# First stage of a fused attention and FFN kernel: block normalisation moved from ScalarE and TensorE to GpSimd, on a transposed copy of the tokens

**Profiler page.** How to read it: one execution, slowest core, us unless ns; L and a number is a source line. 1 busy time by engine, 2 the same in 40 slices (tenths; PEclk the granted TensorE clock), 3 DMA queues, 4 the chain that set the end, 5 groups by cost and what they waited for, 6 DMA issues and landing times.

```text
span 1450.9 us, 23787 instructions
## 1 busy us (share of the span) xinstructions
PE 1395.1 (96%) x7120; PEld 875.1 (60%) x7120; DVE 997.7 (69%) x1588; ACT 797.2 (55%) x1444; POOL 981.2 (68%) x446
## 2 busy tenths in 40 slices
PE   6999999989999999999999999999999699999996
PEld 5887888864455445554455544554454268888885
DVE  5444433777777767777677777777676958878784
ACT  5323222115677766677777767777677544444442
POOL 0000000006999998999999999999899738888883
PEclk9999999989999999999999999999999899999998
DMA  7477454737568766768777866876776024544430
GB/s 276 158 195 264 174 183 150 200 136 153 116 153 186 166 151 154 169 149 179 163 161 165 184 151 147 179 168 150 168 200 136 10 75 123 136 119 134 126 102 37
DMA packets 124969, 222.96 MB, mean 154 GB/s; under 512 B 16197, under 2 KB 67013, under 8 KB 117189
## 3 DMA queue, kind: packets, MB, share of 16 engines
q1 hardware_dynamic: 116232, 158.79, 38.9%
q0 software_dynamic: 8640, 62.92, 21.3%
HBM read 98.92 MB, written 59.24 MB: 109 GB/s over the span
## 4 chain that ended last, share of the span: by engine, by line
PE 65%; DMA 5%; DVE 5%; issue 1%; POOL 0%; SPq 0%; ACT 0%; POOLq 0%; DVEq 0%; ACTq 0%
PE a_s L1108 17%; PE a_o L1120 15%; PE m_pm L612 14%; PE a_s L77 9%; PE a_o L77 4%; PE m_pm L77 3%; DMA m_q<-m_c_lo 2%; DMA a_acc_p<-a_probs 1%; PE a_s L1144 1%; DVE s_w_lo L728 1%; DMA den_d<-a_den 1%; DVE m_nmax L627 1%; PE m_pm L1633 1%; DMA a_den_c<-den_d 1%; DVE s_ag L728 0%
## 5 line engine op out<-in xcount | busy, mean ns | idle before, releaser
L627 DVE TENSOR_REDUCE m_nmax<-m_pm 128x1 f32<-128x1024 f32 x512 | 603.0, 1217 | 195.8 <-PE m_pm L612 193.4
L1034 ACT ACTIVATE a_probs<-a_s 128x512 f32<-128x512 f32 x960 | 525.5, 598 | 205.0 <-PE a_s L1108 186.7
L1108 PE MATMUL a_s<-m_q,m_k 98*128 98x512 f32 x960 | 370.6, 427 | 8.1 <-DVE a_ones L1094 4.3
L1108 PEld LDWEIGHTS a_s<-m_q,m_k 98*128 98x128 f32 x960 | 182.0, 190 | 246.6 <-ACT a_probs L1034 180.5
L612 PE MATMUL m_pm<-m_k,m_q 96*128 96x512 f32 x1024 | 327.3, 402 | 3.5 <-DVE m_nmax L627 3.3
L939 POOL TENSOR_TENSOR a_acc_b<-a_acc_b,a_probs 128x2048 f32<-128x2048 f32 x60 | 283.0, 4717 | 4.4 <-ACT a_probs L1034 1.5
L1120 PE MATMUL a_o<-a_probs,a_vs 128*32 128x512 f32 x2048 | 277.1, 607 | 3.4 <-issue 3.2
L939 POOL TENSOR_TENSOR a_acc_p<-a_probs 128x2048 f32<-128x2048 f32 x32 | 148.2, 4630 | 120.1 <-ACT a_probs L1034 120.0
L612 PEld LDWEIGHTS m_pm<-m_k,m_q 96*128 96x128 f32 x1024 | 192.8, 191 | 45.2 <-DVE m_nmax L627 7.9
L241 POOL TENSOR_TENSOR q_rstd<-q_veps,q_mhalf 128x4 f32<-128x4 f32 x8 | 8.1, 1014 | 228.6 <-DVE q_veps L316 228.6
L939 POOL TENSOR_TENSOR a_acc_b<-a_probs 128x2048 f32<-128x2048 f32 x30 | 146.3, 4878 | 3.6 <-ACT a_probs L1034 3.6
(11 more groups left out here) (138 smaller groups left out, 2000.1 us busy)
## 6 DMA issues: line engine op xcount, KB each, us to landing
a_acc_p<-a_probs POOLq DMA_DIRECT2D x60, 1024.0 KB, 8.6
qk_hi<-q_o_hi SPq DMA_DIRECT2D x64, 256.0 KB, 2.4
qk_lo<-q_o_lo SPq DMA_DIRECT2D x64, 256.0 KB, 2.5
m_q<-qk_hi SPq DMA_DIRECT2D x32, 512.0 KB, 6.6
m_k<-qk_hi SPq DMA_DIRECT2D x32, 512.0 KB, 10.2
v_d<-q_o_v SPq DMA_DIRECT2D x32, 256.0 KB, 2.3
m_q<-qk_lo SPq DMA_DIRECT2D x16, 512.0 KB, 8.9
m_k<-qk_lo SPq DMA_DIRECT2D x16, 512.0 KB, 5.3
```

Source lines behind the costliest of these rows:

```text
L627: self.nc.vector.tensor_reduce(self.nmax[:, r, m:m + 1], self.pm[:, m % 2], AX.X, ALU.max, negate=True).then_inc(self.taken[m % 2], 1)
L1034: nc.scalar.activation(probs[:, (ESTEPS * r + s) % SLOTS, h], score_bank(u, s, h), ACT.Exp, scale=SCALE).then_inc(s_taken, 1)
L1108: nc.tensor.matmul(score_bank(u, s, h), mx.k[r][0:STACK, h, kt * P:(kt + 1) * P], mx.q[r][0:STACK, h, half * QH:(half + 1) * QH], start=Tr ...
```

**Old kernel.**

| what | before |
|---|---|
| time, median of 3 runs (lowest, highest) | 1443.47 us (1443.36, 1452.01) |
| the profiled execution's own time, and its span | 1452.73 us, 1450.9 us |
| busy over the span: PE, DVE, ACT, POOL | 96%, 69%, 55%, 68% |
| PE busy in each 30 us stretch, 30:60 and 60:90 | 30.0 us and 30.0 us |
| the same, 90:120 | 28.9 us |
| the same, each from 120:150 to 240:270 | 30.0 us |
| ACT and DVE busy, 120:150 | 8.8 us and 12.0 us |
| POOL busy in each stretch from 30:60 to 240:270 | 1.0 us or none |
| transposes in the first stage (PE, 128x128) | 128, mean 291 ns |
| a token load of 1 MB issued in 84:128, issue to landing | 15.2 us |
| PE waits in 17:270 | 1.4 us at the first projection, 1.1 us at a transpose, no other |

**Computes.**

```
x = hidden_state                                  # (4, 1024, 512) float32
h = layernorm(x)                                  # (x - mean) / sqrt(var + 1e-5), over 512
q, k, v = h @ Wq.T + bq, h @ Wk.T + bk, h @ Wv.T + bv      # 16 heads of 32
attn = softmax(q @ k.T / sqrt(32)) @ v @ Wo.T + bo
x = x + layernorm(attn)
x = x + layernorm(ffn(layernorm(x)))              # dense 512x512 and gated low-rank experts
```

**Modification.** The host passes a second copy of the tokens, transposed (`xT`, features by tokens). For blocks 1 to 7, its block is loaded into `x_cols`, which lies in the memory of `xT_lo`. `rstd` and `shift`, one number per token, are written to a DRAM tensor `rs_d` (4-byte elements) and read back as two rows, broadcast to all 128 partitions. GpSimd multiplies `x_cols` by the first row and adds the second, in place, in eight operations of 128x512 per block. ScalarE rounds the high part out of it and VectorE subtracts in place. For those blocks the ScalarE normalisation and the TensorE transposes are gone; block 0 keeps them. The rounding and subtracting move to later places in the turn.

```diff
-        rstd = sb("q_rstd", [P, TT])
-        shift = sb("q_shift", [P, TT])
+        rs = sb("q_rs", [P, 2, TT])
+        rstd, shift = rs[:, 0], rs[:, 1]
         mhalf = sb("q_mhalf", [P, TT])
         xn = sb("q_xn", [P, TT, D])
+        rows = nc.alloc_sbuf_tensor_at("q_rows", [P, 2, 2, TB], F32, offset=nc.sbuf_base - 4 * TT * D)
         xT_hi = sb("q_xT_hi", [P, 2, KC, TB], F32R)
         xT_lo = sb("q_xT_lo", [P, 2, KC, TB], F32R)
+        x_cols = nc.alloc_sbuf_tensor_at("q_x_cols", [P, 2, KC, TB], F32, offset=nc.sbuf_base - 4 * 2 * KC * TB)
...
-        TILE_AFTER = {2: 0, 4: 1, 6: 2, 7: 3}
+        HIGH_AFTER = {6: (0,), 7: (1, 2, 3)}
+        HIGH_AFTER_FIRST = {7: (0, 1, 2, 3)}
+        REST_AFTER = {0: (0,), 1: (1,), 2: (2, 3)}
...
+            xT_b = xT.rearrange("(k p) t -> p k t", p=P)
+
             def load_x(n, p):
-                wait(sp, xn_done, TT * (n - 1))
+                wait(sp, shift_done, n - 1)
+                if isinstance(n, int) and n == 2:
+                    sp.wait_ge(xn_done, TT)
                 sp.dma_start(xt[p][:, :, :], x_b[bass.ds(n, 1)].rearrange("o p t d -> p (o t) d")).then_inc(x_in[p], DMA)
 
+
+            def load_xT(n, p):
+                wait(sp, proj_done, NP * (n - 1))
+                sp.dma_start(x_cols[:, p], xT_b[:, :, bass.ds(n * TB if isinstance(n, int) else sp.snap(n * TB), TB)]
+                             ).then_inc(xT_in[p], DMA)
+
+            def store_statistics(n):
+
+                sp.wait_ge(shift_done, n + 1)
+                with nc.allow_non_contiguous_dma(reason="one row per statistic"):
+                    for j in range(2):
+                        sp.dma_start(rs_d[bass.ds(n, 1), j].rearrange("o (t p) -> p (o t)", p=P), rs[:, j]).then_inc(rs_out, DMA)
+
+            def load_rows(n, p):
+                if isinstance(n, int) and n == 1:
+                    sp.wait_ge(tp_done, TT)
+                sp.wait_ge(rs_out, 2 * DMA * n)
+                wait(sp, xs_done, TT * (n - 2))
+                sp.dma_start(rows[:, p], rs_d[bass.ds(n, 1)].rearrange("o j t -> o (j t)").partition_broadcast(P)
+                             ).then_inc(rows_in[p], DMA)
...
             load_x(1, 1)
+            load_xT(1, 1)
...
             def stores(i, p, last):
                 n = 2 * i + p
+                first = isinstance(n, int) and n == 0
                 for m in range(2 * G):
                     s = m % 4
+                    if not (last and p):
+                        if m == (3 if first else 0):
+                            store_statistics(n + 1)
+                        if m == (4 if first else 1):
+                            load_rows(n + 1, 1 - p)
...
+                    if not (last and p) and not (isinstance(i, int) and i == 0 and p == 0):
+                        load_xT(2 * i + p + 1, 1 - p)
                     if not last:
                         load_x(2 * i + p + 2, p)
...
-            with pool.Fori(0, NB) as n:
+            def reciprocal_deviation(n):
                 pool.wait_ge(veps_done, n + 1)
-                nc.gpsimd.tensor_tensor(rstd[:, :], veps[:, :], mhalf[:, :], ALU.pow).then_inc(rstd_done, 1)
+                if isinstance(n, int) and n == 1:
+                    pool.wait_ge(xn_done, TT)
+                wait(pool, rs_out, 2 * DMA * (n - 1))
+                nc.gpsimd.tensor_tensor(rstd, veps[:, :], mhalf[:, :], ALU.pow).then_inc(rstd_done, 1)
+
+            def normalise(n, p, turn):
+
+                pool.wait_ge(rows_in[p], DMA * turn)
+                pool.wait_ge(xT_in[p], DMA * turn)
+                for t in range(TT):
+                    cols = slice(t * P, (t + 1) * P)
+                    x_t = x_cols[:, p, :, cols]
+                    nc.gpsimd.tensor_tensor(x_t, x_t, rows[:, p, 0, cols].unsqueeze(1).to_broadcast([P, KC, P]),
+                                            ALU.mult).then_inc(scaled, 1)
+                    pool.wait_ge(scaled, TT * (n - 1) + t + 1)
+                    nc.gpsimd.tensor_tensor(x_t, x_t, rows[:, p, 1, cols].unsqueeze(1).to_broadcast([P, KC, P]),
+                                            ALU.add).then_inc(xs_done, 1)
+
+            def turn(n, p, landed):
+                reciprocal_deviation(n + 1)
+                normalise(n + 1, 1 - p, landed)
+
+            reciprocal_deviation(0)
+            turn(0, 0, 1)
+            turn(1, 1, 1)
+            with nc.Fori(1, B - 1, engines=(pool.engine,), hint_back_edge=True) as i:
+                for p in range(2):
+                    turn(2 * i + p, p, i + 1)
+            turn(NB - 2, 0, B)
...
+            def normalised_hi(n, p, t):
+                cols = slice(t * P, (t + 1) * P)
+                act.wait_ge(xs_done, TT * (n - 1) + t + 1)
+                wait(act, proj_done, NP * (n - 1))
+                nc.scalar.copy(xT_hi[:, p, :, cols], x_cols[:, p, :, cols]).then_inc(t_hi_done, 1)
...
-                if not last:
-                    normalise(n + 1, 1 - p)
                 for m in range(2 * G):
                     if m in before:
                         before[m]()
                     qk_high(n, m)
-                    if m in TILE_AFTER and not last:
-                        transposed_hi(n + 1, 1 - p, TILE_AFTER[m])
+                    if not last:
+                        for t in (HIGH_AFTER_FIRST if isinstance(n, int) and n == 0 else HIGH_AFTER).get(m, ()):
+                            normalised_hi(n + 1, 1 - p, t)
...
+            def normalised_lo(n, p, t):
+                cols = slice(t * P, (t + 1) * P)
+                dve.wait_ge(t_hi_done, TT * n + t + 1)
+                nc.vector.tensor_sub(xT_lo[:, p, :, cols], x_cols[:, p, :, cols],
+                                     f32(xT_hi[:, p, :, cols])).then_inc(t_lo_done, 1)
...
                     qk_rest(n, m)
-                    if m in TILE_AFTER and not last:
-                        transposed_lo(n + 1, 1 - p, TILE_AFTER[m])
                 for t in range(TT):
                     maxima(n, 2 * G + t)
                     v_tile(n, t)
+                    if not last:
+                        for tile in REST_AFTER.get(t, ()):
+                            normalised_lo(n + 1, 1 - p, tile)
...
                     qk(n, p, m)
-                    if m in TILE_AFTER and not last:
-                        transposes(n + 1, TILE_AFTER[m])
                 v(n, p)
...
+    rs_d = nc.dram_tensor("rs_d", [B * S // TB, 2, TB], F32, kind="Internal").ap()
...
+        "xT": c(np.asarray(L0_attn_hidden_state).reshape(B * S, D).T),
```

More of the change, by code:

```diff
@@ L81, in exact_product, with stage_qkv @@
     return last
-def stage_qkv(nc, mx, x, wqT, wkT, wvT, woT, bq, bk, bv, ident_in, ident, wo_hi, wo_lo, qk_hi, qk_lo, v_d):
+def stage_qkv(nc, mx, x, xT, rs_d, wqT, wkT, wvT, woT, bq, bk, bv, ident_in, ident, wo_hi, wo_lo, qk_hi, qk_lo, v_d):
     with ExitStack() as ctx:
@@ L141, in stage_qkv @@
         tp_done = sem("q_tp_done")
+        xT_in = [sem(f"q_xT_in{p}") for p in range(2)]
+        rs_out = sem("q_rs_out")
+        rows_in = [sem(f"q_rows_in{p}") for p in range(2)]
+        scaled = sem("q_scaled")
+        xs_done = sem("q_xs_done")
         t_hi_done = sem("q_t_hi_done")
@@ L210, in load_unit_1 @@
                 sp.wait_ge(wo_lo_ready, 1)
-                sp.wait_ge(xn_done, TT * (NB - 1))
+                sp.wait_ge(shift_done, NB - 1)
                 mx.load(sp, 1, 1, qk_hi, qk_lo)
@@ L246, in normalise @@
                 act.wait_ge(shift_done, n + 1)
-                wait(act, tp_done, TT * n)
                 for t in range(TT):
@@ L316, in statistics @@
                 nc.vector.tensor_scalar_add(veps[:, :], mv[:, :, 1], EPS).then_inc(veps_done, 1)
-                wait(dve, xn_done, TT * n)
+                if isinstance(n, int) and n == 1:
+                    dve.wait_ge(xn_done, TT)
+                wait(dve, rs_out, 2 * DMA * (n - 1))
                 dve.wait_ge(rstd_done, n + 1)
-                nc.vector.scalar_tensor_tensor(shift[:, :], mv[:, :, 0], -1.0, rstd[:, :],
+                nc.vector.scalar_tensor_tensor(shift, mv[:, :, 0], -1.0, rstd,
                                                ALU.mult, ALU.mult).then_inc(shift_done, 1)
@@ L1699, in build @@
             mx.add_unit(ctx)
-            stage_qkv(nc, mx, t["x"], t["wqT"], t["wkT"], t["wvT"], t["woT"], t["bq"], t["bk"], t["bv"], t["ident"],
+            stage_qkv(nc, mx, t["x"], t["xT"], rs_d, t["wqT"], t["wkT"], t["wvT"], t["woT"], t["bq"], t["bk"], t["bv"], t["ident"],
                       ident, wo_hi, wo_lo, qk_hi, qk_lo, v_d)
```

**After the run.** The kernel now needs 0.6% more time.

The changed kernel takes 1456.11 us (median of 20 runs, 1450.16 to 1465.09), the kernel before 1446.61 us (median of 20 runs, 1443.36 to 1458.68). The ratio is 1.006, with a 95% interval of 1.0042 to 1.0078: slower by 0.6%, where a gain of half a per cent was forecast.

The account below looks back on a forecast made before the run. TensorE's projection stream was taken to bound the first stage, with added work mostly hidden. 12 us from removed transposes less 5 us for a block 2 stall gave 7 us gained: 1436.5 us, between 1430 and 1447.

Parts of the forecast that it names:

- What bounds the stage: First stage: TensorE's projection stream, almost gapless from 17 to 310 us, sets the pace; ScalarE, VectorE and GpSimd wait for it.
- The gain of 12 us from the transposes: Blocks 1 to 7: removing 28 groups of four transposes between projections saves 0.43 us each, 12 us in all.
- 5 to 7 us for the write and the read of the rows: Each turn: the statistics' way to DRAM and back as rows, one term of a block's readiness, 5 to 7 us.
- the strongest way to the other side: Broadcast-row GpSimd operations twice as long, or 4-byte writes 8 us later: turns 3 to 5 us late, about 1460 us.
- 22 to 25 us, no stall in an ordinary turn: Ordinary turn: next block ready some 22 to 25 us into a block of 33.6 us, so TensorE does not stall.
- A stall of 4 to 6 us, once: Block 2, DMA queue already full: slots about 4 us later, so TensorE stalls once for 4 to 6 us.

**Why the prediction was wrong.**

The prediction was 1436.5 us (range 1430 to 1447), the time is 1456.11 us.

The main cause: the store of the statistics, two numbers for each of 512 tokens as 1,024 neighbouring 4-byte writes to DRAM, holds up the DMA queue for 5 to 8 us in each of seven blocks. With the stores left out and everything else in place the kernel took 1429.29 us and the attention stage began at 307.7 us; with them it takes 1456.11 us and begins at 333.5 us, 25.8 us later. With the same numbers written as 32 bytes per partition it took 1437.59 us and the stage began at 316.5 us. With the 4-byte writes made but not waited for it began at 324.0 us; with as many writes of 32 bytes, or 4-byte writes 512 bytes apart, also not waited for, at 312.0 and 311.6 us.

- **What bounds the stage** was read rightly: TensorE's stream sets the end, and each stall of it moves the start of the attention stage.
- **The gain of 12 us from the transposes** is there, and larger. Without the stores the attention stage starts 13.0 us earlier than before, in spite of a stall in block 2 that is 3.8 us longer and of some 2 us more at the lower clock; that makes about 19 us. Besides the transposes, the step between projections fell from 233 to 227 ns (means over some 1,100 steps under 0.25 us each), 6 us on that many matmuls.
- **"5 to 7 us for the write and the read of the rows"**, the way of the statistics to DRAM and back, is the step that failed. In an ordinary block the write takes 11.6 us from sending off to the next instruction and the read 4.6 us: 16.2 us. With 32-byte packets the write takes 2.3 to 5.8 us outside block 2. The prediction had named a late landing of the 4-byte writes as the strongest way to the other side, priced it at 1460 us, and gave a time slower by over 1% a chance of 0.10; the 5 to 7 us stood on no row of such a write. That this 1460 us is near the time is in part luck: by the prediction's own sum a write 8 us longer makes a block ready at 30 to 33 us, inside its 33.6 us, so the turns 3 to 5 us late do not follow from it. Measured were turns 1.5 to 2.5 us late, and 7.2 us once.
- **"22 to 25 us, no stall in an ordinary turn"**: measured 34.5 us from one block's start to the next, where the projections alone need about 33 us. The slack of 9 to 11 us was eaten by the 9 to 11 us that the write and the read took too long and by GpSimd: 11.7 us in place of 10. Four of the turns stall only 1.5 to 1.8 us, but after block 0, where the statistics are sent off later in the turn (at 29.3 us, 12.5 us after its start), it is 7.2 us.
- **"A stall of 4 to 6 us, once" in block 2**: right in kind, too small in size: it is 9.5 us. The forecast was for the additional loads, the statistics and the wait together. The loads alone already make 4.9 us; with the statistics the q and k stores that free the slots stand behind the standstill too. Without SyncE's wait but with the 4-byte stores it was 12.7 us.
- **The clock** was not in the sum. After the long stalls TensorE runs at 1.2 GHz for some matmuls (0.43 us apart where 0.23 us is the rule), which adds about 5 us.

The sum as measured: stalls 24.7 us more, lower clock 5 us more, transposes and shorter step about 19 us less, together some 11 us; the attention stage starts 12.8 us later. Most of the 2 us between is the restart: a block whose turn stalls for 1.6 us takes 34.5 us, where one that does not stall, with the stores left out, takes 32.6 us, 0.3 us more than the stall; for seven stalls that is an estimated 2 us.

The strongest rival, the 2 MB of token loads queued ahead of the statistics, accounts for at most the 2.3 to 5.8 us that remain of the write with 32-byte packets outside block 2. Sending 1 MB of them behind the rows shortened the write by 0.1 to 1.3 us in six of the seven blocks and by 2.8 us in one, and the kernel became slower (1467.80 us): the load then stood in front of the q and k stores, and TensorE waited 24.5 us for their slots.

The Trainium skill's page "DMA: Bandwidth & Descriptors" says in "Rules for kernel authors" that a strided or non-contiguous last dimension lowers to one descriptor per element, and to arrange it contiguous instead. The trace agrees: the changed kernel has 19,589 packets of 4 bytes in all and the one with 32-byte packets 12,421; the difference of 7,168 is 1,024 a block, for 4 KB each.

**What to carry to other kernels.**

When per-token numbers go to DRAM from 128 partitions, keep each partition's numbers together (32 bytes here) and do the reordering on the reading engine; a run of 4-byte elements from different partitions side by side cost 5 to 8 us of the whole queue each time, and the stores queued behind it paid. A store's price is not only its own landing: look in the DMA view at what the queue moves in the microseconds after it. And where a chain has DMA round trips in it, price each from a row of the same shape, or put the lack of one into the range.

**What the runs showed of the hardware that was not expected.**

The 4-byte packets themselves are quick in the records (median 9 ns); it is the 2,048-byte packets behind them that take 1 us and more, against a median of 84 ns, and 4-byte packets 512 bytes apart did not have this effect. What in the memory does it was not shown.

The step between two projection matmuls at 2.4 GHz was 233 ns in the kernel before and 227 ns in all variants without transposes in the stream; in the last block, where score tiles run in between, it is 231 to 232 ns in those too. The cause was not tried.

GpSimd and VectorE slow one another where they overlap. In the changed kernel the seven VectorE subtractions of two SBUF operands that overlap no GpSimd operation take 0.69 us, the other 21 take 0.80 to 1.22 us. GpSimd's additions (the second line below) have a median of 1.62 us where they overlap such a subtraction and of 1.29 us where they do not; of its multiplications (the first line) that overlap one, nine stay at 1.3 us and six take 1.74 us:

```profile
L295 POOL TENSOR_TENSOR q_x_cols<-q_x_cols,q_rows x28: 1259/1296/1747, 45.8 to 276.2; 128x512 f32<-128x512 f32 x28
L298 POOL TENSOR_TENSOR q_x_cols<-q_x_cols,q_rows x28: 1285/1591/3226, 47.2 to 278.0; 128x512 f32<-128x512 f32 x28
L406 DVE TENSOR_TENSOR q_xT_lo<-q_x_cols,q_xT_hi x28: 691/1114/1217, 49.2 to 280.0; 128x512 fp32r<-128x512 f32 x28
```

(View by tile, as above.) The Trainium skill's page "SBUF — State Buffer", section "Who interferes with whom", says that a VectorE instruction with two SBUF inputs contends with a GpSimd instruction that reads SBUF; these rows agree.
